# Latent attention of a four-layer network: weights joined ahead of the loop, one step for the layer, maxima and values by chunks of queries

## The edit

```diff
@@ -88,9 +88,9 @@
                            ("qkv", 192), ("wproj", 64)):
             W[name] = sb("w_" + name, [65, cols])
         for name, cols in (("cq", 64), ("ckv", 64), ("lq", 64), ("lqs", 64),
-                           ("lk", 64), ("lks", 64), ("lv", 64), ("gWq", 64), ("gWk", 64), ("gWv", 64), ("fv", 32), ("fo", 64), ("router", 8)):
+                           ("lk", 64), ("lks", 64), ("lv", 64), ("lcv", 64), ("gWq", 64), ("gWk", 64), ("gWv", 64), ("fv", 32), ("fo", 64), ("router", 8)):
             W[name] = sb("w_" + name, [64, cols])
-        for name, cols in (("aWqk", 256), ("aWv", 256), ("fqk", 96)):
+        for name, cols in (("aWqk", 256), ("aWv", 256), ("fqk", 96), ("lqk", 128)):
             W[name] = sb("w_" + name, [128, cols])
         gate_w = sb("gate_w", [65, 24])
         rel_scale = sb("rel_scale", [128, 1])
@@ -352,6 +352,31 @@
                                          ACT.Copy).then_inc(copied, 1)
 
 
+        with step("turned", "copied", "joined", "kept") as (block, turned, copied, joined, kept):
+            compressed = (FA[0:64, 0, 0:64], FA[0:64, 0, 64:128])
+            joins = ((0, "lq", 0, 0, 0.125), (1, "lk", 0, 64, 1.0), (0, "lqs", 64, 0, 0.125), (1, "lks", 64, 64, 1.0))
+
+            @block.tensor
+            def _(pe):
+                for n, name in enumerate(("cq", "ckv")):
+                    last = nc.tensor.transpose(PS[0:64, n, 0:64], W[name][:, :], ident[0:64, 0:64])
+                last.then_inc(turned, 1)
+                pe.wait_ge(copied, 2)
+                for n, (which, name, _, _, _) in enumerate(joins):
+                    nc.tensor.matmul(PS[0:64, 2 + n, 0:64], compressed[which], W[name][:, :], start=True, stop=True).then_inc(joined, 1)
+                nc.tensor.matmul(PS[0:64, 6, 0:64], compressed[1], W["lv"][:, :], start=True, stop=True).then_inc(joined, 1)
+
+            @block.scalar
+            def _(act):
+                act.wait_ge(turned, 1)
+                for n in range(2):
+                    nc.scalar.activation(compressed[n], PS[0:64, n, 0:64], ACT.Copy).then_inc(copied, 1)
+                for n, (_, _, row, col, scale) in enumerate(joins):
+                    act.wait_ge(joined, n + 1)
+                    nc.scalar.activation(W["lqk"][row:row + 64, col:col + 64], PS[0:64, 2 + n, 0:64], ACT.Copy, scale=scale).then_inc(kept, 1)
+                act.wait_ge(joined, 5)
+                nc.scalar.activation(W["lcv"][:, :], PS[0:64, 6, 0:64], ACT.Copy).then_inc(kept, 1)
+
         def feature_banks(groups, terms, consume):
 
 
@@ latent attention: rotate, latent_attention, wide_maxima_pass and wide_values_pass removed, in their place: @@
-        def rotate(dst, main, swapped, rows, table, x, scale=1.0):
...
-        def latent_attention():
...
-        def wide_maxima_pass():
...
-        def wide_values_pass():
...
+        def latent_attention():
+            q, k = q114, k114
+            main, swapped = FA[:, 0, :], FA[:, 1, :]
+            max_banks = [(0, 1), (1, 2), (2, 3), (0, 2), (2, 4), (0, 2), (0, 3), (0, 3), (0, 3)]
+            units = [(c, j) for c in range(NC) for j in range(3 * c + 3)]
+            order = [("A", 0), ("A", 1), ("A", 2), ("A", 3), ("A", 4), ("T", 0), ("A", 5), ("V", 0), ("V", 1), ("V", 2), ("T", 1),
+                     ("A", 6), ("V", 3), ("V", 4), ("A", 7), ("V", 5), ("V", 6), ("A", 8), ("V", 7), ("V", 8), ("T", 2)]
+            order += [("V", n) for n in range(9, len(units))]
+            def score_bank(n):
+                return 4 - n % 2
+            def O(t):
+                return PS[0:PT, 6 + t // 5, 65 * (t % 5):65 * (t % 5) + 65]
+            def raised_tile(n):
+                return P[0:PT, n % 4, 0:CW]
+            def hidden_columns(n):
+                c, j = units[n]
+                return PT * max(j - 3 * c, 0)
+            with step("linked", "variance", "normed", "turned", "x_low", "x_high", "product", "rotated", "valued", "ready", "scores", "taken",
+                      "max_turned", "max_row", "scores_b", "raised", "summed") as (
+                    block, linked, variance, normed, turned, x_low, x_high, product, rotated, valued, ready, scores, taken,
+                    max_turned, max_row, scores_b, raised, summed):
+                @block.tensor
+                def _(pe):
+                    turn(pe, xn, normed, turned)
+                    for c in range(NC):
+                        for kind in range(2):
+                            if kind == 0:
+                                low_landed(pe, c, x_low)
+                            else:
+                                pe.wait_ge(x_high, c + 1)
+                            rows = slice(64 * kind, 64 * kind + 64)
+                            nc.tensor.matmul(PS[:, (3, 5, 0)[c] + kind, 0:CW], W["lqk"][rows, :], chunk((xT, x2)[kind][rows], c),
+                                             start=True, stop=True).then_inc(product, 1)
+                    pe.wait_ge(rotated, 2)
+                    for t in range(NT):
+                        place = (7, 64 * t) if t < 8 else (3, 0)
+                        last = nc.tensor.matmul(PS[0:PT, place[0], place[1]:place[1] + 64], tile(xT[0:64], t), W["lcv"][:, :], start=True, stop=True)
+                        if t >= 7:
+                            last.then_inc(product, 1)
+                    def query_major(t):
+                        b0, b1 = max_banks[t]
+                        pe.wait_ge(rotated, 2 * (t // 3) + 2)
+                        if t == 0:
+                            pe.wait_ge(rotated, 2 * NC)
+                            pe.wait_ge(ready, 5)
+                        before = [n for n in range(t) if max_banks[n][0] < b1 and b0 < max_banks[n][1]]
+                        if before:
+                            pe.wait_ge(taken, before[-1] + 1)
+                        r = PT * (t % 3)
+                        if b1 == 4:
+                            pe.wait_ge(valued, 2)
+                        for c in range(t // 3 + 1):
+                            nc.tensor.matmul(PS[0:PT, b0 + c, 0:CW], tile(q, t), chunk(k, c), start=True, stop=(c != t // 3))
+                        nc.tensor.matmul(PS[0:PT, b1 - 1, r:CW], ident_bf[0:PT, 0:PT], mask_q[:, 0:CW - r], start=False, stop=True).then_inc(scores, 1)
+                    def turn_maxima(c):
+                        pe.wait_ge(taken, 3 * c + 3)
+                        if c:
+                            pe.wait_ge(max_row, c)
+                        for t in range(3):
+                            last = nc.tensor.transpose(PS[0:1, 5, PT * t:PT * t + PT], negmax[:, 0, 3 * c + t:3 * c + t + 1], ident[0:PT, 0:PT])
+                        last.then_inc(max_turned, 1)
+                    def key_major(n):
+                        c, j = units[n]
+                        first = hidden_columns(n)
+                        pe.wait_ge(max_row, c + 1)
+                        if n >= 2:
+                            pe.wait_ge(raised, n - 1)
+                        if n == 0:
+                            pe.wait_ge(taken, 5)
+                            pe.wait_ge(valued, 2)
+                        o = PS[0:PT, score_bank(n), :]
+                        diagonal_tile = j >= 3 * c
+                        last = nc.tensor.matmul(o[:, first:CW], tile(k, j), q[:, CW * c + first:CW * c + CW], start=True, stop=not diagonal_tile)
+                        if diagonal_tile:
+                            last = nc.tensor.matmul(o[:, first:first + PT], ident_bf[0:PT, 0:PT], mask_k[:, CW - PT:CW], start=False, stop=True)
+                        last.then_inc(scores_b, 1)
+                    def weigh(n):
+                        c, j = units[n]
+                        pe.wait_ge(raised, n + 1)
+                        for t in range(max(j, 3 * c), 3 * c + 3):
+                            last = nc.tensor.matmul(O(t), raised_tile(n)[:, PT * (t - 3 * c):PT * (t - 3 * c) + PT], vv[:, j, 0:65],
+                                                    start=(j == 0 and t in (0, 5)), stop=(j == t), skip_group_check=True)
+                        last.then_inc(summed, 1)
+                    weighed = 0
+                    for kind, n in order:
+                        if kind == "A":
+                            query_major(n)
+                        elif kind == "T":
+                            turn_maxima(n)
+                        else:
+                            key_major(n)
+                            if n >= 2:
+                                weigh(n - 2)
+                    weigh(len(units) - 2)
+                    weigh(len(units) - 1)
+                @block.scalar
+                def _(act):
+                    take_high(act, x_low, x_high)
+                    act.wait_ge(ready, 5)
+                    act.wait_ge(product, 7)
+                    nc.scalar.activation(vv[:, 0:8, 0:64], PS[0:PT, 7, :].rearrange("p (t n) -> p t n", n=64), ACT.Copy).then_inc(valued, 1)
+                    act.wait_ge(product, 8)
```

(55 more changed lines are left out.)

## The program it belongs to

```python
def _L1_attn_ref(x, Wq_comp, Wkv_comp, Wqc, Wqr, Wkc, Wkr, Wv):
    c_q = x @ Wq_comp
    c_kv = x @ Wkv_comp
    q = jnp.concatenate([c_q @ Wqc, rope(c_q @ Wqr)], axis=-1)      # 48 + 16 features
    k = jnp.concatenate([c_kv @ Wkc, rope(c_kv @ Wkr)], axis=-1)
    v = c_kv @ Wv
    wei = jnp.einsum('bqd,bkd->bqk', q, k) / 8.0
    wei = jnp.where(tril, wei, -inf)
    return jnp.einsum('bqk,bkd->bqd', softmax(wei, axis=-1), v)

h = h + _L1_attn_ref(_layernorm(h), ...)
```

## The kernel as it stood

| what | us |
|---|---|
| time, median of three runs | 9179.92 |
| the profiled execution's own time | 9161.32 |
| its span | 9159.7 |
| TensorE (PE) busy | 6801.9 (74%) |
| VectorE (DVE) busy | 4926.8 (54%) |
| ScalarE (ACT) busy | 3482.2 (38%) |
| GpSimd (POOL) busy | 851.6 (9%) |
| mean granted clock | 0.783 of full speed |

### Its profile

One profiled execution on the slowest core, in us unless ns is written; L12 is line 12 of the kernel. 1 busy time (PEld: TensorE's weight loads), 2 busy tenths in 40 slices (PEclk: granted clock), 3 DMA queues, 4 the chain that ended last, 5 costly groups with the idle time before them and its releaser, 6 DMA issues. The chain is left out here.

```text
span 9159.7 us, 114852 instructions
## 1 busy us (share of the span) xinstructions
PE 6801.9 (74%) x38425; PEld 3549.3 (39%) x38425; DVE 4926.8 (54%) x11136; ACT 3482.2 (38%) x8147; POOL 851.6 (9%) x1257
## 2 busy tenths in 40 slices
PE   4796776868677776868669686696776868677776
PEld 2243433434334433434334343343433434334433
DVE  3574535645366544756348464474545645366544
ACT  1172423524244342534325251372423524244342
POOL 0000101010010101101010010100101010010101
PEclk9796777978688787878779686796777968688787
DMA  1200012000020001200021001200012001020001
GB/s 49 63 15 1 23 23 63 15 13 22 21 63 8 15 20 32 58 1 15 19 48 43 1 15 31 63 15 1 23 23 63 15 12 22 20 63 8 15 20 32
DMA packets 239765, 245.34 MB, mean 27 GB/s; under 512 B 75150, under 2 KB 184018, under 8 KB 238962
## 3 DMA queue, kind: packets, MB, share of 16 engines
q1 hardware_dynamic: 229906, 221.70, 10.6%
q10 hardware_dynamic: 9216, 15.77, 0.7%
HBM read 158.74 MB, written 77.24 MB: 26 GB/s over the span
## 5 line engine op out<-in xcount | busy, mean ns | idle before, releaser
L779 DVE TENSOR_REDUCE partmax<-PS 114x1 f32<-114x342 f32 x5760 | 2576.3, 504 | 693.3 <-PE PS L662 536.3
L751 ACT ACTIVATE P<-PS 114x342 f32<-114x342 f32 x4192 | 1612.5, 460 | 1645.8 <-PE PS L682 1220.8
L662 PE MATMUL PS<-k_pair,q_pair 96*114 96x342 bf16 (+1 forms) x1584 | 608.8, 430 | 387.1 <-PEq L50 192.3
L698 PE MATMUL PS<-P,vv 114*32 114x342 f32 x8384 | 818.3, 465 | 0.0
L751 ACT ACTIVATE gates<-PS 114x342 f32<-114x342 f32 x1424 | 547.1, 461 | 191.7 <-PE PS L682 163.4
L662 PE MATMUL PS<-FB 96*114 96x342 bf16 (+1 forms) x1584 | 533.9, 354 | 1.2
L662 PEld LDWEIGHTS PS<-k_pair,q_pair 96*114 96x114 bf16 (+1 forms) x1584 | 244.6, 156 | 711.9 <-DVE partmax L779 310.5
L877 PE MATMUL PS<-xT,gammaT 64*85 64x342 f32 (+1 forms) x1152 | 458.6, 513 | 55.1 <-POOL FB L937 49.5
L682 PE MATMUL PS<-q_pair,k_pair 99*114 99x342 bf16 (+1 forms) x1584 | 499.1, 325 | 0.0
L662 PE MATMUL PS<-tmp 96*114 96x342 bf16 (+1 forms) x1296 | 487.8, 417 | 14.4 <-DVE partmax L779 12.5
L682 PE MATMUL PS<-FB 99*114 99x342 bf16 (+1 forms) x1584 | 461.6, 323 | 8.1 <-ACT P L751 4.1
(11 more groups left out here) (431 smaller groups left out, 10678.7 us busy)
## 6 DMA issues: line engine op xcount, KB each, us to landing
P<-scr_w SPq DMA_DIRECT2D x384, 171.0 KB, 3.2
scr_qa<-parts SPq DMA_DIRECT2D x16, 384.8 KB, 4.6
scr_ka<-P SPq DMA_DIRECT2D x16, 384.8 KB, 5.8
scr_qa<-parts SPq DMA_DIRECT2D x24, 256.5 KB, 7.5
scr_ka<-P SPq DMA_DIRECT2D x24, 256.5 KB, 7.2
q_pair<-scr_qa SPq DMA_DIRECT2D x32, 192.4 KB, 4.2
tmp<-scr_qa SPq DMA_DIRECT2D x32, 192.4 KB, 4.4
scr_qa<-parts SPq DMA_DIRECT2D x8, 769.5 KB, 9.5
```

Source lines behind the costliest of these rows:

```text
L662: last = nc.tensor.matmul(o[:, 0:CW], q[0:rows_a, t // 3, PT * (t % 3):PT * (t % 3) + PT], chunk(k[0:rows_a], kc), start=True, stop=not (m ...
L698: last = nc.tensor.matmul(accumulator(s, u), vv[:, j, 32 * v:32 * v + 32], ring(m, u), start=(j == 0), stop=(j == n_keys(stages[s][1]) - 1))
L751: nc.scalar.activation(ring(m, u), PS[0:PT, n % 3, 0:CW], ACT.Exp).then_inc(raised, 1)
L779: nc.vector.tensor_reduce(part[:, s % 2, row_of(u), t % 3, kc:kc + 1], PS[0:PT, 3 + n % 3, 0:CW], AX.X, ALU.max).then_inc(taken, 1)
```

## Forecast, written ahead of the run

The prediction took TensorE's path as the bound, through barriered steps at 1.2 GHz, then maxima and values. Layer 94 to 54.5 us saves 39.5, eight times 316; less about 8 once, 9180 - 308 = 8872 us, range 8825 to 8930.

## Timing with the edit

Run time went down by 3.6%.

The changed kernel takes 8846.45 us (median of four runs, 8842.92 to 8851.43), beside 9179.89 us of the kernel before in the same comparison: ratio 0.9639, interval 0.9622 to 0.9655, 333 us less.

What follows compares the result with a forecast made beforehand.

Steps and rivals of the forecast that it cites:

- The head: From normalised x to q, k and v: 10.3 us per element, where the old chain needed 43, sized from the grouped block.
- The attention: Maxima and values overlapped, matmuls unchanged: about 31.7 us at full clock, plus 2.5 us slow clock and 2.5 us handing over.
- slow start: Attention after the idle stretch that the rotation leaves on TensorE: 2.5 us added per element for a slow clock.
- handing over the maxima rows: Inside the attention, between maxima and values: 2.5 us added per element.
- strongest way to the slower side: Merged step: clock stays 1.2 GHz, attention 63 us, 13 us more waits; layer about 97, kernel about 9210 us; slower 0.01.
- The normalisation: Start of the layer, per element: unchanged at 5.5 us.
- once-only step: New step ahead of the loop, taking the first projection out of it: about 8 us once.
- The tail: End of the layer, last add and barrier: 2 us per element.

## Review

### Why the prediction was right, term by term

The prediction was 8872 us (8825 to 8930), faster with 0.97; measured were 8846 us. Per element of the batch it put the layer at 54.5 us where it had 94; measured are 52.8 in the first element, and 52.7 instead of 93.0 on average.

**The main cause is the head of the layer, from the normalised x to q, k and v: 43.7 us before, 10.5 us after, 33.2 of the 40.8 us per element.** The new head in front of the two old attention steps (all maxima, then all values) saved 260.8 us in the layers, the new attention behind the old head 52.8 us, both together 321.9 us. The head was foreseen, and sized at 10.3 us from another part of the same kernel that already had the chunked form: first rotary product 3.5 us behind the transposes, then twelve VectorE operations of 0.54 us. That is what it does (3.52 us, then 6.50 us). Borrowing the timeline of a sibling was the best step of the prediction. The borrowed 3.5 us hold because both parts use both row halves of TensorE: with one half alone the first rotary product came 4.60 us behind the transposes.

What the prediction did not do is say what the head's gain consists of. With nothing but the weights joined ahead of the loop, and the other barriered steps kept, the layers lost 71.8 us in all. With q and k also side by side in 128 columns they lost 152.4 us. With the full new head in front of the two old attention steps they lost 260.8 us. So 58% of the head's gain comes with work that is gone: 12 of 18 products of 1.14 us and their evictions, at the low clock, 14.0 us of TensorE's time per element. Three barriered steps went with that work, and the runs do not price their barriers apart. The rest, 108.4 us, is order. Of the order, about 22 us are the second row half: with the rotated weights on the same rows as the others the layers took 22.2 us more and the kernel 8867 us. In the changed kernel a pair of passes, one of each half, starts every 0.57 us at 1.2 GHz; with one half alone a single pass does. The Trainium skill, "TensorE: Matmul & The Clock Gate", section "Part 3: Packing small matmuls — row/col tiling", states that matmuls in different row groups run at the same time. The trace agrees, with passes of both halves that start 0.05 us apart and end about as far apart. VectorE rotates without a gap behind them, with half of its time on reads of PSUM, and TensorE then waits 2.39 us for the last rotation. "TensorEngine Tiling (Array Packing)" in the Trainium skill, section "PSUM Bottleneck", warns that tiling does not speed up the copy out of PSUM, which may become the bottleneck; the trace agrees, by that wait.

**The attention was sized at 36.7 us and has 34.5.** Its work at full clock was right: 31.7 us predicted, 33.73 us busy × 0.93 = 31.4 us measured. So was the size of the loss to a slow start, 2.5 us against 33.73 × 0.07 = 2.4. Its reason is not borne out: the prediction took the idle stretch that the rotation leaves on TensorE. In the changed kernel the granted clock is down at 789.6 us, when that stretch of 2.39 us has only begun. With one row half there is no such stretch, and the attention's first 4.8 us run at 1.2 GHz all the same. So that term was right in size by luck. The mis-sized term is the 2.5 us for handing over the maxima rows: TensorE is idle for only 0.77 us, of which 0.60 is the wait ahead of the last chunk's first scores. The other hand-overs are covered by units that stand between them.

**The interleaving is worth more than the barriers it replaces.** The prediction gave the overlap of maxima and values no saving of its own. With the same single step but all maxima first, the layers took 483.6 us, as much as with the two old steps and their barriers (482.9). Merging alone gave nothing here: the merged step has only banks 0 to 2 for the wide query tiles, where the old maxima step alternated between banks 0 to 2 and 3 to 5, and 3.87 us of waits per element come in place of the barriers. Value units between the query tiles cover these waits and those for the rows. A merged step with alternating banks and all maxima first was not run, so whether merging would pay with them stays open.

**The clock.** The prediction's strongest way to the slower side was a TensorE that never leaves 1.2 GHz, with waits of 13 us besides. Neither came: the granted clock of the attention rose from 0.85 to 0.93. Both kernels start the attention at 1.2 GHz, for 4.8 us before and about 4.7 after. The kernel before has a second such stretch of 6.4 us behind the pause between its two steps, in which six passes took 3.34 us instead of 1.9; that one is gone, and by half of its busy time it cost about 3.2 us, an estimate. With all maxima first, where waits stand between maxima and values again, passes of 0.57 us were back behind them. Half of the attention's gain (3.4 of 6.6 us) is shorter busy time at the same instructions, the other half shorter idle time.

**The rest of the sum.** The normalisation was put at 5.5 us and took 5.46. **The once-only step** was put at 8 us and moved what follows it by 3.7. **The tail** was put at 2 us and took 2.31. The layer before was taken as 94 us and is 93.0 on average, an error of 1 us the other way than the attention's 2.2. So the forecast saving of 308 us stands against 318 us by the spans. The kernel before was timed at 9180 us beside the changed one and at 9174 and 9163 us in two other comparisons, so the further 15 of the measured 333 us are not shown to be an effect of the change.

### What to carry to other kernels

Size a rewritten stage from a sibling in the same trace that already has the new form; it gave the head to 0.2 us. Look first for products and evictions that can be joined or set side by side: with the steps that went with them they were nearly half of the gain here (152 of 322 us in the layers), and need no change of order. Merging steps paid here only where something independent filled the waits, so list, for each wait that stays, which instruction stands in it and which banks it holds.

### What the runs showed of the hardware

With one row half, fp32 passes with 64 rows and 128 columns of weights ran for 7.0 us at a granted clock of 0.50, one every 0.57 us. With both row halves the granted clock rose during the same products: a pass took 0.77 us up to 785.6 us and 0.45 us from 786.4 us on, 4.6 us after the transposes began. It was down again at 789.6 us, right behind the 18 value passes of 2.01 us. In the kernel with the new head and the old attention steps it fell at 788.9 us, while the last of the value passes still ran (TensorE busy for the whole stretch, clock between both levels):

```profile
788.90:789.20 0.30, 0.30 (x3) 0.18 (x2) 0.30 (x1) 0.13 (x1) 0.00 (x0) 0.56 0.00 0
```

So the wait of 2.39 us that follows them in the changed kernel did not bring the clock down; what did is not shown. VectorE's rotary product of 128 x 342 took 0.52 us, the same as 64 x 342 (0.51): two tensors on one tile cost VectorE no more time than one.
